# One corner block of each middle product is shared with the next product instead of being loaded by both

**Trace summary.** The page is one execution under the profiler, slowest core; times in us unless marked ns, Lnnn a source line. Parts: engine busy times, 40 slices in busy tenths (PEclk is TensorE's granted clock), DMA queues, the critical chain, the costliest instruction groups (busy, mean ns, idle before and its releaser), DMA issues.

```text
span 1741.6 us, 19539 instructions
## 1 busy us (share of the span) xinstructions
PE 1729.5 (99%) x7788; PEld 1406.9 (81%) x7788; DVE 1172.2 (67%) x1220; ACT 993.9 (57%) x1271; POOL 0.2 (0%) x4
## 2 busy tenths in 40 slices
PE   9999999999999999999999999999999999999998
PEld 4477888888888888888888888888888888888886
DVE  6988797856555446555465547554497657899986
ACT  1466765344466457756564446554464446667775
POOL 0000000000000000000000000000000000000000
PEclk9999999999999999999999999999999999999999
DMA  9998986455655556455555646464656657999994
GB/s 378 420 386 329 376 328 247 164 188 199 217 218 196 190 193 256 160 198 215 198 185 206 221 173 265 167 215 175 229 208 219 225 209 295 370 361 354 381 381 173
DMA packets 66394, 438.40 MB, mean 252 GB/s; under 512 B 7040, under 2 KB 11264, under 8 KB 13952
## 3 DMA queue, kind: packets, MB, share of 16 engines
q1 hardware_dynamic: 62192, 434.93, 66.4%
q10 hardware_dynamic: 4112, 2.23, 0.4%
HBM read 435.03 MB, written 2.10 MB: 251 GB/s over the span
## 4 chain that ended last, share of the span: by engine, by line
PE 95%; DMA 2%; DVE 1%; SPq 1%; ACT 1%; issue 0%; DVEq 0%; ACTq 0%
PE ps_main L1203 18%; PE ps_main L1205 18%; PE ps_main L1204 18%; PE ps_part L1205 10%; PE ps_part L1204 10%; PE ps_part L1203 10%; PE ps_rows L1219 4%; PE ps_main L1209 3%; DMA land<-in_at 2%; PE ps_h L1213 1%; PE ps_h L1214 1%; PE ps_h L1215 1%; ACT pool L797 1%; DVE pool L1193 1%; PE ps_h L1205 0%
## 5 line engine op out<-in xcount | busy, mean ns | idle before, releaser
L1193 DVE TENSOR_TENSOR pool<-land,pool 128x2048 fp32r<-128x2048 f32 x362 | 825.5, 2288 | 411.3 <-ACT pool L797 280.7
L797 ACT CAST pool<-land 128x2048 fp32r<-128x2048 f32 x298 | 568.2, 1912 | 346.2 <-PE ps_part L1205 195.0
L1203 PE MATMUL ps_main<-pool,x_hi 128*128 128x512 f32 x1416 | 557.8, 394 | 0.8 <-DVE pool L1193 0.7
L1205 PE MATMUL ps_main<-pool,x_lo 128*128 128x512 f32 x1416 | 551.3, 389 | 0.0
L1204 PE MATMUL ps_main<-pool,x_hi 128*128 128x512 f32 x1416 | 551.2, 389 | 0.0
L1203 PEld LDWEIGHTS ps_main<-pool,x_hi 128*128 128x128 f32 x1416 | 266.0, 188 | 56.9 <-issue 1.8
L1205 PEld LDWEIGHTS ps_main<-pool,x_lo 128*128 128x128 f32 x1416 | 265.8, 188 | 55.4
L1204 PEld LDWEIGHTS ps_main<-pool,x_hi 128*128 128x128 f32 x1416 | 266.0, 188 | 54.3 <-issue 1.0
L1203 PE MATMUL ps_part<-pool,x_hi 128*128 128x512 f32 x760 | 300.0, 395 | 0.0
L1205 PE MATMUL ps_part<-pool,x_lo 128*128 128x512 f32 x760 | 295.9, 389 | 0.0
L1204 PE MATMUL ps_part<-pool,x_hi 128*128 128x512 f32 x760 | 295.8, 389 | 0.0
(11 more groups left out here) (131 smaller groups left out, 915.3 us busy)
## 6 DMA issues: line engine op xcount, KB each, us to landing
land<-in_at SPq DMA_DIRECT2D x321, 1024.0 KB, 4.9
land<-in_a SPq DMA_DIRECT2D x64, 1024.0 KB, 5.5
land<-in_a_rows SPq DMA_DIRECT2D x24, 1024.0 KB, 8.6
x_res<-in_x SPq DMA_DIRECT2D x7, 256.0 KB, 11.9
out<-h ACTq DMA_DIRECT2D x7, 256.0 KB, 5.4
land<-in_at SPq DMA_DIRECT2D x4, 256.0 KB, 5.6
agg<-in_xt SPq DMA_DIRECT2D x4, 256.0 KB, 13.6
h<-in_xt SPq DMA_DIRECT2D x4, 256.0 KB, 7.5
```

The source lines that it names most:

```text
L797: nc.scalar.copy(pool[:, HI[v], :], loaded(v)).then_inc(act_groups, 1)
L1193: nc.vector.tensor_tensor(pool[:, RAW[v], :], loaded(v), pool[:, HI[v], :].bitcast(F32), ALU.subtract).then_inc(lo_done, 1)
L1203: nc.tensor.matmul(bank[:, :], tile(hi, jt), block_hi, start=t.first and j == 0, stop=False)
L1205: return nc.tensor.matmul(bank[:, :], tile(lo, jt), block_hi, start=False, stop=t.final and j == GJ - 1)
```

**Starting point.**

| | before |
|---|---|
| median of 3 runs | 1743.48 us |
| the profiled execution's own time | 1743.37 us |
| its span | 1741.6 us |
| TensorE (PE) busy | 1729.5 us, 99% |
| VectorE (DVE) busy | 1172.2 us, 67% |
| ScalarE (ACT) busy | 993.9 us, 57% |
| mean DMA rate | 252 GB/s |
| loads of a matrix cell from `in_at`, 1 MB each | 321 |
| granted TensorE clock, mean | 0.999 |

**Task.**

```python
x = _layernorm(x + _L0_gnn_ref(...))   # (alpha*adj + (1-alpha)*I) @ x, over its row sums, @ W.T + b, relu
x = _layernorm(x + _L1_gnn_ref(...))   # x @ W_self + (adj @ x / deg) @ W_neigh
x = _layernorm(x + _L2_gnn_ref(...))   # 3 rounds: v = mlp(adj @ u); u = mlp(adj @ v); only the last v is used
x = _layernorm(x + _L3_gnn_ref(...))   # adj/rowsum @ x @ W_in + adj.T/colsum @ x @ W_out
```

**Change tried.** The function `corner(p)` named one cell in each of the products 1 to 6, (second row, first row) in that product's order. It was left out of the shared cells, and the next product loaded it again, as `left`. The function and both its uses are gone: that cell is now shared like the others, and the next product (2 to 7) does not load it.

```diff
-def corner(p):
-
-    if not 1 <= p <= NPROD - 3:
-        return []
-    r0, r1 = rows_of(p)[:2]
-    return [(r1, r0)]
...
     order = rows_of(p)
-    left = corner(p - 1)
     if p == NPROD - 2:
-        return [(row, g, False) for row in order for g in [g for r, g in left if r == row] + list(range(row, NG))]
+        return [(row, g, False) for row in order for g in range(row, NG)]
     r0, r1, r2 = order[:3]
     out = [(r1, r1), (r2, r2), (r2, r1), (r0, r0), (r1, r0), (r2, r0)]
     for i, row in enumerate(order[3:], 3):
-        out += [(row, row)] + [(row, g) for r, g in left if r == row] + [(row, g) for g in order[:i]]
-    shared = [(row, g) for i, row in enumerate(order) for g in order[:i] if (row, g) not in corner(p)]
+        out += [(row, row)] + [(row, g) for g in order[:i]]
+    shared = [(row, g) for i, row in enumerate(order) for g in order[:i]]
```

**Outcome.** New time over old: 1.0034, so close to no change.

The changed kernel takes 1748.78 us (median of 8 runs, 1748.31 to 1749.57), against 1743.4 us for the kernel before in the same session: 5.4 us more. The ratio is 1.0034 with a 95% interval of 1.0025 to 1.0044 (1.0031 from the two medians). Its profiled execution took 1749.42 us, with a span of 1747.6 us.

What follows compares the result with a forecast made beforehand. TensorE was taken to bound the kernel wherever the change acts. Nothing gained from six loads, nothing lost from spills and some tenths of a us for held buffers gave 1743.9 us, range 1742.6 to 1748.5 us.

Steps and rivals of the forecast that it cites:

- TensorE sets the time, and the saved loads bring nothing: Where the change acts, TensorE has no gap to give back, so removing six loads, casts and subtractions gains nothing.
- The six spills cost nothing: Six added spills of 0.59 us, with an addition for each, lie off the path and lose nothing.
- The risk is a cell that keeps two of the 13 buffers at a product's start: At six product starts one more cell keeps 2 of 13 buffers until its x chunk is known, delaying the next load.
- The kept cell is itself work that fills the gap, so the cost is some tenths of a us: At the product starts, TensorE can work on the kept cell during the gap, mostly covering it: some tenths of a us in all.
- The six starts are alike: The loss was priced equally at each of six product starts: 4.2 us each, or 1 us each.
- the way to the other side: No ready cell at six starts: 4.2 us each, about 25 us, 1768 us; slower by over 0.2% had chance 0.25.
- A cell is ready one cast and one subtraction after it lands: At the product starts, the delayed next load's cell is ready 4.2 us after it lands.
- The price of a wait: TensorE's waits at the six starts were counted by their length alone, 4.2 us or 1 us each.

**Why the prediction was wrong.**

It said 1743.9 us, in a range of 1742.6 to 1748.5, and the time is 1748.78: just above the range. The chance was put on no change, 0.71; a loss of over 0.2%, as it came out with 0.3%, had 0.25.

- *TensorE sets the time, and the saved loads bring nothing*: right. With the corners of products 1 to 5 shared and that of product 6 loaded twice, five loads, casts and subtractions fewer gave 1743.92 us against 1742.84, a ratio of 1.0006 whose interval holds 1.
- *The six spills cost nothing*: nothing contradicts it. The five of that same kernel cost nothing that could be resolved, and the loss of product 6 came in full in a kernel without any spill more (next step).
- *The risk is a cell that keeps two of the 13 buffers at a product's start*: right, and this is the main cause. The kernel before, changed only so that the corner cell of product 6 keeps its two buffers until x of the first row is known, took 1748.34 us against 1742.84 and has the same 4.2 us wait.
- *The kept cell is itself work that fills the gap, so the cost is some tenths of a us*: this is the step that failed. The gap is the time in which the x chunk of the first row is being computed, and the kept cell's second use needs that very chunk. In the trace TensorE stands idle 4.22 us in front of just this second use, and x_lo of that chunk, the remainder after the rounding to x_hi and the last part of x to be made, ends the wait. A held cell can fill a gap only if its own input does not come from what the gap waits for.
- *The six starts are alike*: also wrong, and the way to the other side was priced by it, as six waits of 4.2 us (1768 us; 25.2 us on 1743.5 is 1768.7) or of 1 us (1749.5 us, a number near the result by luck). It was one wait of 4.2 us, and not for a preparation but for x. Product 6 sends its chunks through an MLP and then a layer norm. In the changed kernel its first chunk needs 17.8 us from the addition of the partial sum to the end of x_lo (1271.47 to 1289.23). In products 1 to 5 it is 14.3, 16.8, 15.2, 15.0 and 15.1 us; product 1 has a norm too. Of these five only product 2 has a wait of TensorE of over 0.5 us in that time, of 0.75 us. That the latency decides which start loses fits these rows, but no run varied it alone.
- *A cell is ready one cast and one subtraction after it lands*: not in product 6. VectorE, busy with the norm, left a cell that was cast at 1282.86 us without its subtraction until 1290.99. With that subtraction put ahead of the norm the kernel took 1747.13 us, and the wait was 2.46 us. VectorE's order also delays x itself: x_lo started 2.8 us after the x_hi that it needs was cast, because the norm of the second row stood ahead of it. Up to 2.8 of the 4.22 us may lie there, an estimate from the starts and ends in the changed kernel's trace; no run shows it.
- *The price of a wait*: the prediction counted idle time only. After the 4.22 us the granted clock was 0.50, and twelve matmuls took 5.26 us instead of 2.72. That is 2.5 us more, over a third of the 6.8 us of the event. This clock belongs to a rule in the Trainium skill, "TensorE: Matmul & The Clock Gate", section "What's actually happening": "the default state is throttled, and activity releases the throttle." The trace agrees: the granted clock was 0.50 in the 5.4 us behind the wait, in which TensorE was busy for 5.33 us, and 0.97 in the 5.3 us after them.

The main cause is then: in product 6 the shared corner cell holds two buffers while the first chunk goes through its MLP and layer norm. TensorE has neither of the next two cells prepared, (3, 1) and (3, 2), waits 4.2 us for x, and loses 2.5 us to the half clock. Holding these two buffers alone cost 5.5 us, as much as the whole change (5.4). Sharing cell (1, 0) and loading cell (2, 0) twice instead took the wait away, but the kernel still took 1745.66 us; where those 2.8 us go stays open.

**What to carry to other kernels.**

When a change keeps a buffer longer, ask what its next user waits for: if that is the result the engine is already short of, the buffer is dead weight for just that time, whatever the busy shares say. Look for the longest latency among the stages that repeat, here the one with both the MLP and the norm, and apply the change stage by stage; five of these six places took it at no cost that could be resolved, though they also gained nothing. The total wait of a load queue for shared cells (905.0 us before, 920.3 after) does not tell which wait matters.

**What the runs showed of the hardware.**

A short wait of TensorE may cost more than its length, and not in proportion. Behind the wait of 4.22 us the whole next cell ran at half clock. In the kernel with the subtraction moved ahead of the norm, the wait was 2.46 us, and the clock fell only after TensorE had started again: the first starts were 0.31 us and then three times about 0.23 us apart, seven later ones 0.43 us, and the stretch of 5.2 us had a granted clock of 0.67. Behind the waits of 0.87 us, in the kernel before, in the one with only product 6's corner loaded twice and in the one with cell (2, 0) loaded twice instead, the granted clock stayed at 1.00. So it did from 12 to 20 us of the changed kernel, behind a wait of 1.97 us for a load.
